# Two conditioned transformer blocks: output projections by token, gates by token through DRAM, and other engines for three small steps

**Profiler page.** One profiled execution on the slowest core, in us unless ns is written; L12 is line 12 of the kernel. 1 busy time (PEld: TensorE's weight loads), 2 busy tenths in 40 slices (PEclk: granted clock), 3 DMA queues, 4 the chain that ended last, 5 costly groups with the idle time before them and its releaser, 6 DMA issues.

```text
span 87.9 us, 3550 instructions
## 1 busy us (share of the span) xinstructions
PE 80.9 (92%) x1462; PEld 61.6 (70%) x1462; DVE 69.2 (79%) x215; ACT 44.5 (51%) x94; POOL 38.6 (44%) x65
## 2 busy tenths in 40 slices
PE   5979799999989999999999999999999598999960
PEld 5958586785859578887887975786865284686730
DVE  5399987696998999769845978799999889767160
ACT  4300818974670594162594889396940470431600
POOL 7337456140466272439740451812409118687000
PEclk9999999999999999999999999999999999999997
DMA  1999611021211000000000020110111000000303
GB/s 23 348 309 310 250 34 40 12 58 34 58 24 34 17 7 0 0 0 7 0 4 0 0 57 18 30 45 17 45 50 41 0 7 4 0 0 7 109 11 119
DMA packets 3712, 4.68 MB, mean 53 GB/s; under 512 B 752, under 2 KB 3184, under 8 KB 3696
## 3 DMA queue, kind: packets, MB, share of 16 engines
q1 hardware_dynamic: 3552, 4.33, 15.7%
q10 hardware_dynamic: 144, 0.12, 0.4%
HBM read 2.74 MB, written 0.52 MB: 37 GB/s over the span
## 4 chain that ended last, share of the span: by engine, by line
PE 80%; DVE 6%; DMA 3%; issue 3%; POOL 3%; ACT 2%; DVEq 0%; POOLq 0%
PE work L793 13%; PE work L801 12%; PE slot L723 10%; PE slot L743 9%; PE work L696 9%; PE work L679 9%; PE work L761 6%; PE work L782 5%; PE work L706 4%; DMA x_tok<-x_dram 3%; PE work L673 3%; ACT masked_T L451 2%; DVE x_tok L629 1%; POOL x_hat L414 1%; DVE stats L533 1%
## 5 line engine op out<-in xcount | busy, mean ns | idle before, releaser
L484 ACT ACTIVATE hidden<-work,vec 128x256 f32<-128x256 f32 x24 | 10.8, 473 | 15.3 <-PE work L793 15.3
L407 POOL TENSOR_TENSOR rstd<-mean_var,half_neg 128x2 f32<-128x2 f32 x16 | 11.1, 699 | 14.0 <-DVE mean_var L538 13.7
L430 POOL TENSOR_TENSOR x_mod<-x_mod,ada 128x256 f32<-128x256 f32 x16 | 9.9, 616 | 14.0 <-DVE x_mod L555 14.0
L422 POOL TENSOR_TENSOR diag<-vec,row_max 128x512 f32<-128x512 f32 x8 | 8.4, 1049 | 12.8 <-DVE row_max L564 12.8
L793 PE MATMUL work<-x_mod,w 128*128 128x256 f32 x48 | 13.5, 393 | 0.1
L621 DVE SCALAR_TENSOR_TENSOR gated<-work,vec,ada 128x256 f32<-128x256 f32 x16 | 7.6, 478 | 5.0 <-PE work L801 4.4
L801 PE MATMUL work<-hidden,w 128*128 128x256 f32 x48 | 11.5, 380 | 0.0
L723 PE MATMUL slot<-masked_T,plain_T 32*32 32x128 f32 x512 | 10.7, 274 | 0.3 <-ACT probs_T L469 0.3
L451 ACT ACTIVATE masked_T<-work,vec 128x256 f32<-128x256 f32 x16 | 6.3, 489 | 8.9 <-PE work L696 8.9
L793 PEld LDWEIGHTS work<-x_mod,w 128*128 128x128 f32 x48 | 8.2, 189 | 2.2 <-issue 0.8
L743 PE MATMUL slot<-diag,one_quad 32*32 32x256 f32 x128 | 8.9, 381 | 0.9 <-issue 0.9
(11 more groups left out here) (60 smaller groups left out, 137.0 us busy)
## 6 DMA issues: line engine op xcount, KB each, us to landing
v_own<-v_tok SPq DMA_DIRECT2D x32, 36.0 KB, 2.3
w<-weights_dram SPq DMA_DIRECT2D x2, 384.0 KB, 5.1
w<-weights_dram SPq DMA_DIRECT2D x1, 576.0 KB, 6.0
x_tok<-x_dram SPq DMA_DIRECT2D x4, 128.0 KB, 3.4
out_dram<-x_tok SPq DMA_DIRECT2D x4, 128.0 KB, 2.1
w<-weights_dram SPq DMA_DIRECT2D x2, 192.0 KB, 5.1
w<-weights_dram SPq DMA_DIRECT2D x1, 320.0 KB, 6.8
vec<-vectors_dram ACTq DMA_DIRECT2D x1, 118.0 KB, 3.1
```

The costliest lines, as they stand in the source:

```text
L407: pool.tensor_tensor(rstd[:, c], mean_var[:, c, :, 1], half_neg[:], ALU.pow).then_inc(rstd_ready, 1)
L422: pool.tensor_tensor(diag[:, c, pair].rearrange("p (n q) -> p n q", q=SEQ), eye.unsqueeze(1).broadcast_to([P, PAIR * CT * HPG, SEQ]), row_ ...
L430: pool.tensor_tensor(by_seq(x_mod[:, c]), by_seq(x_mod[:, c]), ada_of(layer, 3 * part + SHIFT, c), ALU.add).then_inc(mod_ready, 1)
L484: act.activation(hidden[:, c, f], bank_of("ff1", layer, c, f)[:, 0:CW], GELU[layer], bias=column(B_FF1[layer] + f)).then_inc(act_taken, 1)
```

**Old kernel.**

| | before |
|---|---|
| time, median of 3 runs | 91.46 us (90.3 to 91.99) |
| profiled execution: time, span | 89.69 us, 87.9 us |
| TensorE (PE) busy | 80.9 us (92%) |
| VectorE (DVE) busy | 69.2 us (79%) |
| ScalarE (ACT) busy | 44.5 us (51%) |
| GpSimd (POOL) busy | 38.6 us (44%) |
| chain that ended last, TensorE's share | 80% |
| chain, next shares | VectorE 6%, DMA 3%, issue 3%, GpSimd 3% |
| granted TensorE clock, mean | 0.994 |

**Reference program.**

```python
shift1, scale1, gate1, shift2, scale2, gate2 = split(silu(c) @ w_ada + b_ada, 6)   # per sequence
h = layernorm(x) * (1 + scale1) + shift1
q, k, v = h @ w_q, h @ w_k, h @ w_v               # layer 1 adds biases; 16 heads of 8 channels
a = softmax(scale * q @ k.T) @ v                  # within each sequence, per head
x = x + gate1 * (a @ w_o + b_o)
h = layernorm(x) * (1 + scale2) + shift2
x = x + gate2 * (gelu(h @ w_1 + b_1) @ w_2 + b_2)   # 512 hidden features in layer 0, 256 in layer 1
```

**Modification.**

- The output projection and the second feed-forward product take the activations as the stationary operand, one tile of 128 tokens at a time, and the weights as the moving one. The result has tokens on the partitions; `turn_gate` is gone.
- The gates are needed by token. `rows_of` computes both gates of a layer with sequences on the partitions, `rows_add` adds their bias, `rows_out` writes them to DRAM, and `spread` reads them back four times, each row broadcast to 32 partitions (1 MB per layer, `by_token`).
- The bias of the projection is multiplied by the gate on GpSimd (`gain`) and added to `x_tok` there (`base`), ahead of the residual add. `gate` multiplies the product by the gate on VectorE. Eight of the 16 residual adds (`RES_POOL`) run on GpSimd, the others on VectorE.
- Five of the 16 pairs of score groups (`TURNED`), not the eight pairs 0, have the maximum subtracted on TensorE. Where that differs between chunks, other mixes of the Q and K weights are needed; the weights of each layer get two more blocks of 128 columns.
- Of the 16 normalisings, 5 run on GpSimd (8 before), 3 on ScalarE as `scale * x + bias` (none before), 8 on VectorE (8 before). For ScalarE, GpSimd multiplies the negated mean by the inverse deviation (`center`).
- Small constants move from VectorE to GpSimd, one zeroing of `v_own` from VectorE to ScalarE. Layer 1's product with V writes its columns in another order, so that `norm` reads and writes them in that order.
- The second layer's weights are issued at a place of the list (`more`). All places are new, and so are the places of the idle products (`WARM`, 11 before, 12 after).

```diff
-TURNED = ((0,), (0,))
-ON_PE = ()
-ON_POOL = (
-    (0, 0, 1), (0, 1, 1), (0, 2, 1), (0, 3, 1), (1, 0, 1), (1, 1, 1), (1, 2, 1), (1, 3, 1),
-)
+TURNED = (
+    (0, 1, 0), (0, 2, 0), (1, 1, 0), (1, 2, 1), (1, 3, 0),
+)
+ON_POOL = (
+    (0, 3, 0), (1, 0, 1), (1, 1, 0), (1, 1, 1), (1, 2, 0),
+)
+ON_ACT = (
+    (0, 1, 0), (1, 0, 0), (1, 3, 0),
+)
+RES_POOL = (
+    (0, 0, 0), (0, 2, 1), (0, 3, 0), (0, 3, 1), (1, 0, 0), (1, 0, 1), (1, 2, 0), (1, 2, 1),
+)
...
+            def rows_out_of(layer, _, __):
+
+                sp.wait_ge(rows_ready, nth("rows_add", layer, 0))
+                sp.dma_start(gate_rows[layer].rearrange("b (t n) -> t b n", t=TILES),
+                             gates[:, layer]).then_inc(rows_out[layer], 16)
+
+            def spread(layer, _, __):
+
+                sp.wait_ge(rows_out[layer], 16)
+                for b in range(SEQ_PER_TILE):
+                    sp.dma_start(by_token[QUAD * b:QUAD * (b + 1), layer].rearrange("p t n -> p (t n)"),
+                                 gate_rows[layer, b:b + 1].broadcast_to([SEQ, TILES * 2 * P])).then_inc(spread_in[layer], 16)
...
+            def gain(layer, c, _):
+
+                pool.wait_ge(adds_in, 16)
+                pool.wait_ge(spread_in[layer], 16 * SEQ_PER_TILE)
+                tiles = slice(CT * c, CT * (c + 1))
+                pool.tensor_tensor(add_token[:, layer, tiles], by_token[:, layer, tiles],
+                                   b_token[:, layer].unsqueeze(1).broadcast_to([P, CT, 2 * P]),
+                                   ALU.mult).then_inc(added_ready, 1)
+
+            def base(layer, c, part):
+
+                pool.wait_ge(added_ready, nth("gain", layer, c))
+                wait_for_hat(pool, layer, part, c)
+                tokens = x_tok[:, CT * c:CT * (c + 1)]
+                pool.tensor_tensor(tokens, tokens, rows_of_tokens(add_token, layer, c, part),
+                                   ALU.add).then_inc(base_ready, 1)
+
+            def res(layer, c, part):
+
+                pool.wait_ge(base_ready, nth("base", layer, c, part))
+                pool.wait_ge(dve_taken, dve_nth("gate", layer, c, part))
+                tokens = x_tok[:, CT * c:CT * (c + 1)]
+                pool.tensor_tensor(tokens, tokens, by_tile(gated[:, c]), ALU.add).then_inc(pool_x_updated, 1)
...
+            def center(layer, c, part):
+
+                pool.wait_ge(neg_ready, nth("neg", layer, c, part))
+                pool.wait_ge(rstd_ready, nth("rstd", layer, c, part))
+                pool.tensor_tensor(mean_rstd[:, c], mean_neg[:, c], rstd[:, c], ALU.mult).then_inc(center_ready, 1)
...
+            def hat(layer, c, part):
+
+                act.wait_ge(center_ready, nth("center", layer, c, part))
+                for t in range(CT):
+                    last = act.activation(x_hat[:, c, t], x_tok[:, CT * c + t], ACT.Identity,
+                                          bias=mean_rstd[:, c, t:t + 1], scale=rstd[:, c, t:t + 1])
+                last.then_inc(act_hat_ready, 1)
...
             def gate(layer, c, part):
 
                 writer = ("ff2" if part else "proj", layer, c, 0)
+                dve.wait_ge(spread_in[layer], 16 * SEQ_PER_TILE)
                 dve.wait_ge(vec_ready, vec_nth(*writer))
-                dve.scalar_tensor_tensor(by_seq(gated[:, c]), by_seq(bank_of(*writer)[:, 0:CW]),
-                                         column((B_FF2 if part else B_O)[layer]),
-                                         ada_of(layer, 3 * part + GATE, c), ALU.add,
-                                         ALU.mult).then_inc(dve_taken, 1)
+                dve.tensor_tensor(by_tile(gated[:, c]), by_tile(bank_of(*writer)[:, 0:CW]),
+                                  rows_of_tokens(by_token, layer, c, part), ALU.mult).then_inc(dve_taken, 1)
...
-                pe.matmul(dst[:, 0:CW], w[layer][:, W_O:W_O + P], src, start=True, stop=True).then_inc(vec_ready, 1)
-
-            def turn_gate(layer, c, part):
-                dst = free_bank("turn_gate", layer, c, part)
-                pe.wait_ge(dve_taken, dve_nth("gate", layer, c, part))
-                turn_tiles(dst, lambda t: gated[:, c, P * t:P * (t + 1)], vec_ready)
+                for t in range(CT):
+                    last = pe.matmul(dst[:, P * t:P * (t + 1)], src[:, P * t:P * (t + 1)], w[layer][:, W_O:W_O + P],
+                                     start=True, stop=True)
+                last.then_inc(vec_ready, 1)
...
-                    at = W_FF2[layer] + P * f
-                    last = pe.matmul(dst[:, 0:CW], w[layer][:, at:at + P], hidden[:, c, f],
-                                     start=f == 0, stop=f == FF[layer] - 1)
+                for t in range(CT):
+                    for f in range(FF[layer]):
+                        at = W_FF2[layer] + P * f
+                        last = pe.matmul(dst[:, P * t:P * (t + 1)], hidden[:, c, f, P * t:P * (t + 1)],
+                                         w[layer][:, at:at + P], start=f == 0, stop=f == FF[layer] - 1)
```

More of the change, by code:

```diff
@@ L47 @@
 B_ADA = (BIAS0, BIAS0 + 6)
[L48 to L52, removed]
+B_FF1 = (BIAS0 + 12, BIAS0 + 16)
+B_QK = BIAS0 + 18
+ROW_BV0 = BIAS0 + 22
 VEC_COLS = ROW_BV0 + HEADS
-W_ADA, W_MASKED, W_PLAIN, W_V = 0, 6 * P, 7 * P, 8 * P
+W_ADA, W_QK, W_V = 0, 6 * P, 8 * P
 W_O, W_FF1 = 9 * P, 10 * P
 W_FF2 = tuple(W_FF1 + f * P for f in FF)
-W_COLS = tuple(W_FF2[n] + FF[n] * P for n in range(2))
+W_MORE = tuple(W_FF2[n] + FF[n] * P for n in range(2))
@@ new lines @@
+        "silu": {0: (4.39,)},
+        "consts": {0: (5.32,)},
+        "cond": {0: (5.55,), 1: (5.21,)},
+        "ada": {0: (6.36,), 1: (8.2,)},
+        "rows_of": {0: (5.89,)},
+        "rows_add": {0: (7.34,)},
+        "rows_out": {0: (8.4,)},
+        "spread": {0: (10.83,)},
+        "more": {0: (4.9,)},
+        "gain": {0: (17.41, 23.84, 18.7, 20.73)},
+        "stat": {0: (3.72, 5.3, 6.6, 7.8), 1: (24.14, 28.83, 33.15, 38.24)},
+        "aggr": {0: (4.25, 6.22, 7.66, 8.38), 1: (24.9, 29.41, 33.91, 38.77)},
@@ new lines @@
+        "exp": {0: (15.87, None, None, 24.39), 1: (15.29, 16.75, 19.99, 27.28)},
+        "turn": {0: (17.09, None, None, 29.89), 1: (16.48, 17.7, 22.66, 30.5)},
+        "pv": {0: (19, 21.97, 27.02, 31.39)},
+        "inv": {0: (19.85, 23.27, 27.87, 32.89)},
+        "norm": {0: (20.24, 24.54, 28.47, 33.55)},
+        "fold": {0: (20.72, 25.04, 29.55, 34.05)},
+        "proj": {0: (21.44, 26.02, 30.86, 36.25)},
+        "gate": {0: (22.3, 27.48, 31.63, 36.91), 1: (34.39, 38.98, 43.56, 50.01)},
@@ L171, in schedule @@
                                        for part, places in parts.items()
-                                       for chunk, at in enumerate(places))]
+                                       for chunk, at in enumerate(places) if at is not None)]
 SCHEDULE = schedule()
-READER = {"masked": "mask", "plain": "copy", "v": "copy_v", "ff1": "gelu", "cond": "ada", "turn_hat": "mod", "pv": "norm",
-          "turn_rows": "rows", "proj": "gate", "ff2": "gate", "turn_gate": "res"}
+READER = {"masked": "mask", "plain": "copy", "v": "copy_v", "ff1": "gelu", "cond": "ada", "rows_of": "rows_add",
+          "turn_hat": "mod", "pv": "norm", "turn_rows": "rows", "proj": "gate", "ff2": "gate"}
 ACT_READERS = ("mask", "copy", "copy_v", "gelu")
 DVE_READERS = ("ada", "mod", "norm", "rows", "gate")
-VEC_WRITERS = ("cond", "turn_hat", "pv", "turn_rows", "proj", "ff2", "turn_gate")
+VEC_WRITERS = ("cond", "rows_of", "turn_hat", "pv", "turn_rows", "proj", "ff2")
 LIN_WRITERS = ("masked", "plain", "v", "ff1")
@@ L203, in release @@
         return READER[kind], layer, chunk, 1 if kind == "ff2" else part
-    return "exp_turned" if part in TURNED[layer] else "exp" if step[1:] in ON_PE else "sub", layer, chunk, part
+    return "exp_turned" if step[1:] in TURNED else "sub", layer, chunk, part
 def homes(kinds, count):
@@ L226, in before, with keys_of, windows, bias_of @@
     return (layer - 1, chunk, 1) if layer else None
+def keys_of(kind, layer, chunk):
+    return tuple(int(kind == "masked") ^ ((layer, chunk, pair) in TURNED) for pair in range(PAIRS))
+def windows(layer):
+    found = []
+    for chunk in range(CHUNKS):
+        for kind in ("masked", "plain"):
+            if keys_of(kind, layer, chunk) not in found:
+                found.append(keys_of(kind, layer, chunk))
+    return found
+WINDOWS = (windows(0), windows(1))
+W_COLS = tuple(W_MORE[n] + (len(WINDOWS[n]) - 2) * P for n in range(2))
+def bias_of(kind, layer, chunk):
+    first, second = keys_of(kind, layer, chunk)
+    return 2 * first + second
 BUSY = 8
-def two_blocks(nc, x, vectors, weights0, weights1, out):
+def two_blocks(nc, x, vectors, rows, adds, weights0, weights1, gate_rows, out):
     with ExitStack() as ctx:
@@ L250, in two_blocks @@
         b_ada1 = sb("b_ada1", [P, 2, 6])
-        b_masked = sb("b_masked", [P, HPG])
+        b_masked = sb("b_masked", [P, 4, HPG])
+        b_rows = sb("b_rows", [BATCH, 2, 2 * P])
```

(58 more changed lines are left out.)

355 lines of the change are left out of this document (183 added, 172 removed).

**Effect.** Change in run time: +3.5%.

| | before | after |
|---|---|---|
| time, median of 4 runs each | 91.72 us (90.3 to 92.42) | 93.07 us (92.29 to 95.58) |
| ratio to before | 1 | 1.0349, 95% interval 1.0265 to 1.0433 |
| profiled execution: time, span | 89.69 us, 87.9 us | 92.29 us, 90.4 us |
| TensorE busy, rest of the span | 80.9 us, 7.0 us | 77.5 us, 12.9 us |
| VectorE busy | 69.2 us | 71.2 us |

The change made the kernel slower by 3.5%; the ratio compares undisturbed runs of both, which is why it is not the ratio of the medians (1.015). TensorE has 3.4 us less to do and stands idle 5.9 us more.

What follows compares the result with a forecast made beforehand. TensorE, 80% of the chain of waits, was taken as the bound: 3.5 + 3.0 = 6.5 us removed, waits take back about half, 6.5 - 3.3 = 3.2, so 91.5 to 88.3 us, between 85.6 and 91.6.

Steps and rivals of the forecast that it cites:

- 6.5 us leave TensorE: On TensorE: 3.5 us from dropping the turning back of the gated product, 3.0 us from three fewer matmul maximum subtractions.
- Nothing comes back by the finer products: On TensorE: four products by token of V take 0.44 us, where two of the old projection take 0.43.
- waits take back half, 6.5 - 3.3: Waits on VectorE and GpSimd take back about half of TensorE's saving, leaving 3.2 us, 91.5 to 88.3.
- must still deliver its shifts in time: GpSimd, given 24 adds and 8 products, some 25 us, less three diagonals, still has to deliver its shifts in time.
- VectorE stays near 69 us and becomes a second limit: VectorE: +4.1 us for three pairs' subtractions and transposes, -3.3 for eight residual adds; second limit in layer 1's attention.
- The way to the other side: Gates via DRAM come late behind layer 2's weights; TensorE stands about 5 us early, 93.5 us; slower by over 2%: 0.14.

**Why the prediction was wrong.**

**The outcome.** Forecast were 88.3 us, 3.2 less than before; measured was a ratio of 1.0349. The main cause is the bias work that the change puts on GpSimd, eight products and sixteen adds, 22.2 us of its time. With these left out, and everything else of the change kept, the kernel ran at 0.9881 (0.9742 to 1.0021) of the time before, 4.7 points lower, and the part of the run behind the start took 67.3 us instead of 70.5. The same work added to the kernel before lengthened that part from 69.8 to 72.0 us, by one profile, of the longest of its four runs. The second cause is the start: TensorE kept its slow pace until 9.6 us, which makes 2.0 us of the 2.5 between the two profiled runs. The sum of the two profiles is thus: the change without its bias work gained 2.5 us behind the start and 0.3 at the end, the bias work cost 3.3 and the start 2.0.

It is not shown that the slow start belongs to the change. The first products of the kernel before, with only GpSimd's work added, ran just as slowly; but all six profiles of the changed kernel and its variants with the usual 8 idle products ahead started slowly, and of the kernel before one started fast. With 28 idle products, which brings the fast pace ahead of the first useful product, the changed kernel took 95.78 us and the kernel before 97.05. So with either of the two causes taken away no loss was measured.

**Step: 6.5 us leave TensorE.** Nearly right. The transposes of the gated product are gone, and the matmuls that subtract the maximum fell from 8.9 to 5.6 us busy. "Nothing comes back by the finer products" was a little too round: together the second feed-forward product and the projection are busy 0.8 us more. The new product for the gates, 1.7 us busy, was left out of the sum. Over the whole run TensorE's busy time fell by only 3.4 us, because the slow start stretches its first products; behind the start it fell by 5.3 us, from 68.1 to 62.8.

**Step: waits take back half, 6.5 - 3.3.** This is the step that failed: behind the start TensorE's idle time rose by 6.0 us, from 1.7 to 7.7, more than the 5.3 that it was less busy. Without GpSimd's bias work it was 5.9 us less busy and 3.4 us more idle than before, so a take-back of 3.3 was near the truth for everything but that work. The bias work takes another 3.3 us, and nothing was set aside for it. The forecast had its amount nearly right (some 25 us for the products and all 24 adds; they took 28.0, as an add took 0.73 to 0.75 us and not 0.62) and wrote that GpSimd "must still deliver its shifts in time", but priced it as if an engine at 44% had room. GpSimd takes its steps in a fixed order, and it makes the inverse deviation of every normalising. One bias product waited for gates that layer 1 first uses on VectorE 33 us later, and held up a deviation by 2 us; two bias operations then ran beside the normalising, which took 1.96 us for its two operations instead of about 0.6, and TensorE stood 2.46 us. In all TensorE waited 4.4 us for VectorE's normalisings where before it had no such wait. With the bias products of layer 1 placed later it waited 1.9 us and the ratio was 1.0146; without the bias work it waited 0.4 us.

**What of the bias work's price is located.** Of the 3.3 us, 2.4 are lost between the start and the fourth gate of layer 0, by the profiles with and without the bias work; there TensorE stood 1.33 and 2.46 us for two normalisings beside bias operations. With layer 1's bias products placed later, 1.7 us were won by that gate, but 0.7 at the end, since the moved products then stood ahead of a normalising that GpSimd does itself; and 0.7 us is also what two profiles of kernels alike in this differed by. Of the rest, the waits behind GpSimd's order and the slower normalisings beside it were not told apart: with the bias adds kept off the normalisings these took 0.35 us again, but TensorE stood 0.91 us elsewhere with nothing to wait for. In the kernel before with the bias work added, without a table, the waits that appeared are of the same kinds: 0.7 us for a normalising of VectorE, 0.4 us for a diagonal, and 0.4 us instead of 0.2 for GpSimd's normalisings.

**Step: VectorE stays near 69 us and becomes a second limit.** Its busy time was 71.2 us. The subtraction and transpose for three more pairs were sized well (667 and 682 ns), and the residual add fairly (487 ns instead of 410, since one of the eight took 0.93 us). The surplus is the normalising, 5.5 to 8.2 us, which the sum left as it was. Whether VectorE became a second limit in layer 1's attention was not isolated; over the whole run TensorE's listed waits for VectorE's attention steps come to 1.6 us.

**The way to the other side.** The forecast named a late table of gates as the strongest way to a loss, 93.5 us. That this is close to the time measured is mostly luck. The mechanism was only partly that one: layer 1's table came late, at 34.1 us, behind the moves of V and not behind weights, and it had a part in one wait of TensorE of 2.5 us in the middle, not 5 us early on. At 14 chances in 100 the case was priced too low, above all because it stood on the table alone.

**What to carry to other kernels.**

Before work is moved to an engine that looks half idle, read what the critical path takes from that engine in between: an engine that makes a small input of every stage (here the inverse deviation, 0.7 us) must be free at that moment, and its share of busy time doesn't say so. A step that waits for a transfer belongs behind everything else that its engine owes in that time, not at the first place where its data may be there; and look at what it delays at its new place, since here most of what such a move won by the middle of layer 0 was lost again later. And compare two profiles from a mark behind the start, since the start alone moved them by 2 us here.

**What the runs showed of the hardware that was not expected.**

- VectorE's normalising (SBUF to SBUF, one tensor and two scalars) takes 0.335 us alone. Of the 16 after, seven lasted 0.64 to 1.30 us, each beside a GpSimd operation on two tensors in SBUF; of the 16 before, three did. Beside GpSimd's inverse deviation, 0.7 us on 128x2, it kept its 0.34 us. VectorE's residual add, with two tensors in SBUF, went from 0.43 to 0.93 us once, beside a GpSimd add. Operations that read PSUM, the transposes and the statistics kept their times. Written with a second tensor input, the normalising stood still in the same places. With GpSimd's adds kept off, 15 of 16 were back at 0.34 us.
- TensorE's pace doubled at very different times in kernels whose first 4.8 us are alike: records came 0.11 us apart from 5.5 us on in the profile before, from 9.6 us after, and only from 12.6 us in the kernel before with GpSimd's work added, though TensorE worked without a gap over 0.65 us from 1.03 us on. The granted clock read 1.00 throughout.
- TensorE stood still for about 1 us in the middle of a group with nothing to wait for: once, 0.88 us, before; twice, 1.13 and 1.09 us, with 20 more idle products at the start; once, 0.99 us, in the changed kernel with the same 20; but never over 0.2 us in the changed kernel as it is. No run shows what these stalls are.
